# A three-layer graph attention kernel: the prologue works on pairs of tiles, VectorE takes Wh out of PSUM with the bias, and the adjacency is converted in plain order, nine units ahead

## The chip, the cores and the metric

One NeuronCore of a Trainium2 chip runs the whole program. The metric is the device time of one execution in microseconds, as the median of several runs. The core has five engines with their own instruction queues: TensorE (PE; its weight loads are shown as PEld), VectorE (DVE), ScalarE (ACT), GpSimd (POOL) and SyncE (SP), which here only issues transfers. They meet in semaphores alone.

## The reference

`x` is 4096 x 64 in float32, `adj` a 4096 x 4096 int32 matrix of zeros and ones. Three attention layers share this matrix. With `h = relu(layernorm(x))`:

```
Wh = h @ W                                  # 4096 x 64
e[i,j] = leaky_relu(u[i] + v[j] + c, alpha) # u, v: Wh times two vectors
att = softmax over j of e where adj[i,j] > 0
out = att @ Wh
```

Layer 0 (alpha 0.01, c = 0) adds a bias to `out` and adds that to `x`. Then `h = relu(layernorm(x))` again, and layers 1 and 2 (alpha 0.2) follow, each with `h = 0.2 x + 0.8 elu(att @ Wh)`. The three states of h, side by side, times `mlp_w` plus `mlp_b`, are added to x and are the output.

## The kernel before, in words

Leaky relu is piecewise linear, so exp(e[i,j]) is a product of a row term and a column term, with one pair of terms where u + v + c is negative and another where it is positive. The kernel therefore needs no exp per edge. For each row block it makes two 0/1 masks in fp8 (edge and negative, edge and positive) and multiplies them as weights with `Y`, the columns of Wh times exp(v) and times exp(alpha v), each split into three bf16 parts.

**Blocks, groups, units.** The 4096 rows i are eight blocks of 512 (`NB`; pair = b // 2, u = b % 2). The columns j are eight groups of 512 (`NG`). One block times one group is a unit: 64 units a layer. For a unit ScalarE writes four tiles of signs of u + v (`group_signs`, L731; in layers 1 and 2 VectorE makes one of the four). VectorE ands them with the edge bits (L1133, the negative mask, `neg_ready`) and xors to the positive mask (`positive`, L1113, `pos_ready`). TensorE then does 32 products (L507) and counts `bits_used`. Layer 0 has four slots for masks, and four for signs (`TSLOTS`).

**Adjacency in layer 0.** SyncE brings each unit as 1 MB of int32 into one of four stages (`STAGES`, L399), as soon as the unit four before is converted. A convert makes one bit per entry: VectorE's L818, or ScalarE's L694 (a Sign over the same 2048 elements) for i % 4 == 2. The two blocks of a pair have different bits of the same bytes, so the odd block's unit goes to `oddbits`, which has two places, and a join (L827, L830) ors it into `mask`. Before the change the units of the two blocks alternate: block 0 group 0, block 1 group 0, block 0 group 1 and so on. `AHEAD` = 14 units are converted before block 0; after that the loop on VectorE does unit 8b + g + 14 in group g of block b. Layers 1 and 2 read `mask` and no adjacency.

**Prologue.** Four quarters of x: VectorE takes the mean off (L845 to L847), ScalarE squares (L702), VectorE sums (L852), GpSimd makes the power -1/2 (L572, L574), VectorE scales (L858) into H. TensorE turns H tile by tile (L439) and projects it (L458); ScalarE copies hT with relu (L643), then v, u (L655) and Wh (L656) out of PSUM. Then for each group of columns m: q (L898 to L901), exponentials on ScalarE, product on VectorE (L911), high part as a cast on ScalarE (L683), rest on VectorE (L917), middle part on ScalarE (L688), low part on GpSimd (`low`, L586), and a rescale (L926) once the global maximum is known. Five groups (`EARLY`) are made ahead of block 0 and three in it. Two places of `yf` serve all of them, so product m waits for the low part of m - 2. The values u go through DRAM to be spread over the partitions.

**Inside a block.** The epilogue of the block before (`rows`, steps 0 to 8), the next h (`next_h`, L1073) and the take of its share of the output (L937) are put between the groups at written places. From block 3 on, ScalarE and VectorE also make a group of the next layer's Y: ScalarE's high part in group 2, VectorE's rest in group 4, ScalarE's middle part behind its own signs of group 5. ScalarE turns out hT in group 7 and Wh in group 0 of the next block. Every queue is in order; no planner moves anything.

Of the kernel before, what the change touches and what calls it, by code (L numbers as in the profile page):

```python
# [37 lines left out]
C = 64  # L38
# [33 lines left out]
AHEAD = 14  # L72
ACT_LATE = 2
# [14 lines left out]
def build(nc, x, adj, bias0, mlp_b, w, wT, a0, lT, attn, lin_b, mlp_w, u_rows, out):  # L88
# [3 lines left out]
    with ExitStack() as ctx:  # L92
# [76 lines left out]
        centred = sem("centred")  # L169
        squared = sem("squared")  # L170
# [94 lines left out]
        def squares(t):  # L265
            return mask[:, 2, :].bitcast(F32)[:, 0:T * C].rearrange("p (t c) -> p t c", t=T)[:, t, :]


        hT_first = mask[:, 3, :].bitcast(F32)[0:C, 0:N].rearrange("p (b w) -> p b w", b=NB)

        def made_of(layer, k, half):

            made = ps[:, k, 1:3, 0:2 * RW].rearrange("p b (i c) -> p b i c", i=2)
            if half is None:
                return made
            return made[:, half:half + 1] if layer < 0 else made[:, :, half:half + 1]

        def by_two(layer, ap, half):

            if layer < 0:  # L280
                return ap.rearrange("p (b i) c -> p b i c", i=2)
# [3 lines left out]
        def sum_rows(layer):  # L285
            return P if layer else C

        def turned_h(layer, pair, u):
            return hT_first[0:C, 2 * pair + u, :] if layer < 0 else hT[:, :]
# [22 lines left out]
        def group_of(i):  # L312

            return i // 16, i % 2, i % 16 // 2

        def by_act(i):
            return i % 4 == 2

        def wait_converted(eng, i):

            acts = (i + 2) // 4
# [5 lines left out]
        def wait_all_converted(eng):  # L327

            for i in range(NB * NG - STAGES, NB * NG):
                if i % 4 > 1:  # L330
                    wait_converted(eng, i)
# [48 lines left out]
        def _(sp):  # L380
            for n in range(QUARTERS):
                sp.dma_start(X[:, quarter(n), :], x_v[:, quarter(n), :]).then_inc(x_in[n], 16)
            for c in (slice(0, C), slice(C, P)):
                sp.dma_start(rhs[c, :, 0:C], w).then_inc(params_in, 16)
            sp.dma_start(wT_sb[:, :, :], wT).then_inc(params_in, 16)
            sp.dma_start(avu[:, 0, :], a0).then_inc(params_in, 16)
            sp.dma_start(lT_sb[:, :, :, :], lT).then_inc(params_in, 16)
            sp.dma_start(attn_sb[:, :], attn).then_inc(params_in, 16)
            sp.dma_start(linb_sb[:, :], lin_b).then_inc(params_in, 16)
            for c in (slice(0, C), slice(C, P)):  # L390
                sp.dma_start(rhs[c, :, C + 2:RW], mlp_w).then_inc(params_in, 16)
            sp.dma_start(bias_sb[:, :], bias0).then_inc(params_in, 16)
            sp.dma_start(mlpb_sb[:, :], mlp_b).then_inc(params_in, 16)
# [17 lines left out]
        def _(pe):  # L411
# [15 lines left out]
            def turn(layer, pair, u, half=None):  # L427
# [9 lines left out]
                if layer < 0:  # L437
                    for i in range(BT):
                        last = pe.transpose(bank(k, 0)[0:C, i * P:(i + 1) * P], H[:, (2 * pair + u) * BT + i, :], ident[:, :])  # L439
                else:  # L440
                    for i in range(BT // 2) if half is None else (half,):
                        h = hn[:, k, 2 * i:2 * i + 2, :].rearrange("p i c -> p (i c)")
                        last = pe.transpose(bank(k, 0)[:, i * P:(i + 1) * P], h, ident[:, :])  # L443
                last.then_inc(turned, 1)

            def project(layer, pair, u, half=None):
# [7 lines left out]
                for i in range(BT)[tt(half)]:  # L454
                    if layer < 0:
                        at = i % 2 * RW
                        h = turned_h(layer, pair, u)[:, i * P:(i + 1) * P]
                        last = pe.matmul(bank(k, 1 + i // 2)[:, at + cols.start:at + cols.stop], h, rhs[0:C, 0, cols], start=True, stop=True)  # L458
                    else:
                        at = i // 2 * RW  # L460
                        c = slice(i % 2 * C, i % 2 * C + C)
# [758 lines left out]
```

## Time and profile before

| | us |
|---|---|
| median of 3 runs (lowest, highest) | 740.07 (739.71, 741.35) |
| the profiled execution, its own time | 739.21 |
| its span, first to last instruction | 737.4 |
| TensorE busy | 608.9 (83%) |
| VectorE busy | 614.1 (83%) |
| ScalarE busy | 495.5 (67%) |
| GpSimd busy | 97.2 (13%) |

The profile is one execution. Busy times overlap, so they don't sum to the span; what matters is which engine is full in a stretch, and what an idle one waited for. A row of a timeline has start, duration, engine, line, operation, out<-in with shapes and the count of merged instructions, and in brackets the idle time ahead with what ended it.

### The profile page before, as it was taken

The numbers are of one execution on the slowest core, as the hardware profiler recorded it, in microseconds if no ns is written. First come the engines' busy times: TensorE is split into PE (matmuls) and PEld (weight loads), VectorE is DVE, ScalarE is ACT, GpSimd is POOL, SyncE is SP. The second block draws the span as 40 slices with busy tenths as digits, with TensorE's granted clock in tenths as the row PEclk, the third lists the DMA queues.
The fourth block names the chain that finished last, engine by engine and source line by source line (L and its number), as shares of the span: only waits on it lengthen the run. The fifth ranks groups of instructions, "written<-read, shape, count | busy, mean of one in ns | idle before, by whom it ended". The sixth has DMA issues, their size and how long they took to land.

```text
span 737.4 us, 16408 instructions
## 1 busy us (share of the span) xinstructions
PE 608.9 (83%) x6525; PEld 579.3 (79%) x6525; DVE 614.1 (83%) x1353; ACT 495.5 (67%) x879; POOL 97.2 (13%) x81
## 2 busy tenths in 40 slices
PE   2924579997887987576999999988489999999975
PEld 2714578887886976566999999987389999999965
DVE  5787899999999977399878999997499788877783
ACT  2648795997898995087377777783376866768640
POOL 2231511013021121114000111010020000000000
PEclk9999879999999999877999999999789999999999
DMA  6893688886966200000000000000001000000000
GB/s 251 317 406 142 253 288 312 331 326 239 357 267 257 102 3 16 1 1 22 9 17 16 15 7 11 16 1 16 1 2 29 22 24 2 22 24 24 9 1 15
DMA packets 16199, 76.96 MB, mean 104 GB/s; under 512 B 3002, under 2 KB 4346, under 8 KB 7930
## 3 DMA queue, kind: packets, MB, share of 16 engines
q1 hardware_dynamic: 12512, 69.56, 24.7%
q10 hardware_dynamic: 3610, 6.34, 2.9%
q8 instruction: 52, 0.85, 0.5%
q14 instruction: 25, 0.20, 0.1%
HBM read 74.79 MB, written 1.10 MB: 103 GB/s over the span
## 4 chain that ended last, share of the span: by engine, by line
PE 52%; DVE 22%; ACT 9%; issue 8%; POOL 4%; DMA 3%; SPq 1%; DVEq 0%; ACTq 0%; POOLq 0%
PE ps L507 49%; ACT signs L731 7%; DVE room L1133 3%; DMA room<-adj_dram 3%; DVE room L1113 3%; POOL small L574 2%; DVE S L1024 2%; PE ps L462 2%; DVE mask L818 1%; DVE hn L1073 1%; DVE num L1038 1%; DVE S L1029 1%; DVE yf L917 1%; DVE yf L911 1%; POOL Y L586 1%
## 5 line engine op out<-in xcount | busy, mean ns | idle before, releaser
L731 ACT ACTIVATE signs<-U,vc 128x512 int8<-128x512 f32 x640 | 402.5, 712 | 22.6 <-DMA U<-u_rows_dram 6.9
L507 PE MATMUL ps<-Y,room 128*128 128x195 bf16 x4096 | 372.5, 251 | 49.8 <-DVE room L1113 41.6
L507 PEld LDWEIGHTS ps<-Y,room 128*128 128x128 fp8e4 x4096 | 356.9, 99 | 61.5 <-issue 45.1
L1133 DVE SCALAR_TENSOR_TENSOR room<-mask,signs 128x512 uint32<-128x512 uint32 x192 | 137.7, 717 | 26.6 <-issue 23.3
L1113 DVE SCALAR_TENSOR_TENSOR room<-mask,room 128x512 uint32<-128x512 uint32 x192 | 138.5, 721 | 0.9
L507 PE MATMUL ps<-room 128*128 128x195 bf16 x1024 | 97.3, 256 | 9.2 <-DVE room L1113 5.4
L507 PEld LDWEIGHTS ps<-room 128*128 128x128 fp8e4 x1024 | 91.7, 101 | 12.1 <-issue 6.6
L507 PE MATMUL ps<-Yodd,room 128*128 128x195 bf16 x1024 | 91.2, 249 | 7.1 <-DVE room L1113 6.0
L507 PEld LDWEIGHTS ps<-Yodd,room 128*128 128x128 fp8e4 x1024 | 88.4, 98 | 8.4 <-issue 4.9
L1024 DVE TENSOR_REDUCE S<-ps 128x260 f32<-128x780 f32 (+1 forms) x54 | 44.9, 874 | 35.9 <-PE ps L507 35.9
L970 DVE TENSOR_SCALAR signs<-U,nvc 128x512 uint8<-128x512 f32 x128 | 64.8, 506 | 0.0
L586 POOL TENSOR_TENSOR Y<-yf,Y 128x520 bf16<-128x520 f32 x16 | 28.1, 1757 | 179.9 <-ACT Y L688 179.9
L643 ACT ACTIVATE hT<-ps 128x256 f32<-128x256 f32 (+1 forms) x27 | 9.5, 353 | 58.4 <-PE ps L443 58.4
L783 ACT ACTIVATE S<-S 128x256 f32<-128x256 f32 (+1 forms) x18 | 7.1, 396 | 61.4 <-DVE S L1045 61.4
L818 DVE TENSOR_SCALAR oddbits<-room 128x2048 uint8<-128x2048 int32 x32 | 40.2, 1257 | 4.1 <-DMA room<-adj_dram 4.1
L688 ACT CAST Y<-yf 128x520 bf16<-128x520 f32 x16 | 10.2, 634 | 38.9 <-DVE yf L917 38.9
L694 ACT ACTIVATE mask<-room,half_one 128x2048 int8<-128x2048 int32 x16 | 31.9, 1996 | 1.0 <-DMA room<-adj_dram 1.0
L598 POOL TENSOR_TENSOR yf<-Wh,bd 128x260 f32<-128x260 f32 x20 | 21.4, 1087 | 82.3 <-ACT bd L676 82.3
L443 PE MATMUL ps<-ident,hn 128*128 128x128 f32 x48 | 10.2, 283 | 20.0 <-DVE hn L1073 10.8
L572 POOL TENSOR_SCALAR small<-mv 128x4 f32<-128x4 f32 (+1 forms) x9 | 4.0, 445 | 157.3 <-DVE mv L1060 157.3
L458 PEld LDWEIGHTS ps<-rhs,mask 64*128 64x128 f32 x64 | 14.2, 325 | 12.4 <-ACT mask L643 10.5
L458 PE MATMUL ps<-rhs,mask 64*128 64x66 f32 x64 | 15.8, 425 | 9.4 <-ACT mask L643 9.4
(112 smaller groups left out, 427.4 us busy)
## 6 DMA issues: line engine op xcount, KB each, us to landing
room<-adj_dram SPq DMA_DIRECT2D x64, 1024.0 KB, 7.0
U<-u_rows_dram ACTq DMA_DIRECT2D x24, 256.0 KB, 3.2
X<-x_dram SPq DMA_DIRECT2D x4, 256.0 KB, 3.6
out_dram<-X SPq DMA_DIRECT2D x7, 128.0 KB, 3.1
out_dram<-X SPq DMA_DIRECT2D x2, 64.0 KB, 1.9
rhs<-w_dram SPq DMA_DIRECT2D x2, 48.0 KB, 3.5
rhs<-mlp_w_dram SPq DMA_DIRECT2D x2, 48.0 KB, 2.3
signs<-wT_dram SPq DMA_DIRECT2D x1, 48.0 KB, 2.9
```

The source lines that it names most:

```text
L458: last = pe.matmul(bank(k, 1 + i // 2)[:, at + cols.start:at + cols.stop], h, rhs[0:C, 0, cols], start=True, stop=True)
L462: last = pe.matmul(bank(k, 1 + i % 2)[:, at + cols.start:at + cols.stop], hT[c, i // 2 * P:(i // 2 + 1) * P], rhs[c, (layer + 1) % LAYERS, ...
L507: last = pe.matmul(bank(u, i)[:, k * PARTS * E1:(k + 1) * PARTS * E1], weights(s, which, jj, i), yhat(layer, j, k), start=(j == 0 and k == ...
L586: pool.tensor_tensor(parts(layer, m, 2), yf[:, m % 2, :, :, :], parts(layer, m, 1), ALU.subtract).then_inc(y_built, 1)
L598: last = pool.tensor_tensor(yf[:, m % 2, :, k, :], Wh[:, t, :], wide(bd[:, k, t], E1), ALU.mult)
L694: act.activation(edges(pair, g).bitcast(I8), stage(i % STAGES), ACT.Sign, bias=half_one[:, :], scale=-1.0).then_inc(stage_read_act, 1)
L731: last = act.activation(s8[:, jj * BW:(jj + 1) * BW], urow(layer, pair, u), ACT.Sign, bias=vc[:, j:j + 1])
L818: dve.tensor_scalar(to.bitcast(U8), stage(i % STAGES), 0.0, float(BIT[u]), ALU.is_gt, ALU.mult).then_inc(stage_read, 1)
L970: last = dve.tensor_scalar(s8[:, jj * BW:(jj + 1) * BW], urow(layer, pair, u), nvc[:, j:j + 1], float(BIT[0] | BIT[1]), ALU.is_lt, ALU.mult)
L1024: last = dve.tensor_reduce(S[:, t, k, :], ps[:, u, t, k * PARTS * E1:(k + 1) * PARTS * E1].rearrange("p t (q c) -> p t c q", q=PARTS), AX. ...
L1113: dve.scalar_tensor_tensor(out=slot(s, 1), in0=edges(pair, g), scalar=bit, in1=slot(s, 0), op0=ALU.bitwise_and, op1=ALU.bitwise_xor).then_ ...
L1133: dve.scalar_tensor_tensor(out=slot(s, 0), in0=edges(pair, g), scalar=bit, in1=signs[:, g % TSLOTS, :], op0=ALU.bitwise_and, op1=ALU.bitwi ...
```

## The change

The prologue is written anew. In short:

- ScalarE's queue issues six of the eleven parameter transfers, SyncE five.
- Mean and variance come from `bn_stats` and `bn_aggr` per tile on VectorE. Two quarters of H are made by ScalarE (one ACTIVATE a tile, with scale and bias per partition), two by VectorE.
- H is turned in pairs of tiles, as in later layers: two transposes a block instead of four. The projections read alternate halves of the partitions.
- `first_out` on VectorE takes u, v and Wh out of PSUM, and adds layer 0's bias to Wh. GpSimd's add of the bias to X (L606) goes; `mean` gets N times the bias.
- Units are converted in plain order, `AHEAD` is 9, and no join is made ahead. ScalarE converts units 2, 6, 8 and 12 of each 16 from unit 9 on: 13 of 64 instead of 16.
- ScalarE makes the signs of groups 0 and 1 in the prologue, and both batches of u are stored there.

```
-AHEAD = 14
-ACT_LATE = 2
+AHEAD = 9
+ACT_LATE = 1
+JOIN_LATE = 2
+SIGNS_AT, FIRST_SIGNS = (7, 8), 3
...
         def group_of(i):
-            return i // 16, i % 2, i % 16 // 2
+            return i // 16, i // NG % 2, i % NG
         def by_act(i):
-            return i % 4 == 2
+            return i >= AHEAD and i % 16 in (2, 6, 8, 12)
...
             def normalise(n):
+                act.wait_ge(shift_ready, n + 1)
+                for t in range(quarter(n).start, quarter(n).stop):
+                    last = act.activation(H[:, t, :], X[:, t, :], ACT.Identity, scale=small[:, 2, t:t + 1], bias=small[:, 3, t:t + 1])
+                last.then_inc(h_ready, NB // QUARTERS)
...
+            def moments(n):
+                t = range(quarter(n).start, quarter(n).stop)
+                dve.wait_ge(x_in[n], 16)
+                for i in t:
+                    last = dve.bn_stats(first_stats[:, i, :], X[:, i, :])
+                link(last)
+                for i in t:
+                    last = dve.bn_aggr(first_mv[:, i, :], first_stats[:, i, :])
+                last.then_inc(var_ready, 1)
...
+            moments(0)
+            moments(1)
+            shift(0)
...
+            moments(2)
+            shift(1)
...
+            moments(3)
...
+            normalise(2)
             convert(0)
+            normalise(3)
...
+            def first_out(pair, u):
+                b = 2 * pair + u
+                dve.wait_ge(projected, b + 1)
+                made = made_of(u, None)
+                dve.tensor_copy(by_two(tiles(vu, pair, u), None), made[:, :, :, C:C + 2]).then_inc(vu_ready, 1)
+                dve.tensor_copy(by_two(tiles(vc, pair, u).rearrange("p (t o) -> p t o", o=1), None), made[:, :, :, C:C + 1])
+                bias = bias_sb[:, :].rearrange("p (o c) -> p o c", o=1).broadcast_to([P, 2, C])
+                for k in range(2):
+                    last = dve.tensor_tensor(by_two(tiles(Wh, pair, u), None)[:, k, :, 0:C], made[:, k, :, 0:C], bias, ALU.add)
+                last.then_inc(wh_ready, 1)
+
+            for b in range(NB):
+                first_out(b // 2, b % 2)
+                if b < EARLY:
+                    q_of(0, b, b, b + 1)
+                if 0 <= b - 1 < EARLY:
+                    product(0, b - 1)
+                if 0 <= b - 2 < EARLY:
+                    rest(0, b - 2)
+                if b + 1 < AHEAD:
+                    convert(b + 1)
...
                         i = b * NG + g + AHEAD
-                        if layer == 0 and i % 2 == 0 and AHEAD < i <= NB * NG:
-                            join(i // 2 - 1)
+                        if layer == 0 and i - JOIN_LATE < NB * NG and (i - JOIN_LATE) // NG % 2:
+                            join(i - JOIN_LATE)
                         if layer == 0 and i < NB * NG and not by_act(i):
                             convert(i)
```

## Rows read from the trace of the kernel before

**Rows 1.** Windows up to block 3: length, busy by engine, TensorE clock, DMA share, GB/s.

```profile
0.00:62.55 62.55, 27.34 (x124) 21.91 (x124) 44.85 (x102) 28.32 (x67) 17.88 (x22) 1.00 0.85 329
62.55:103.26 40.71, 25.39 (x208) 23.51 (x209) 34.98 (x59) 34.86 (x52) 12.50 (x4) 0.79 0.50 183
103.26:156.43 53.17, 48.43 (x547) 45.84 (x545) 52.36 (x112) 43.77 (x73) 6.76 (x6) 1.00 0.88 324
156.43:184.85 28.42, 23.73 (x269) 22.35 (x267) 28.17 (x60) 23.19 (x40) 6.17 (x5) 1.00 0.73 272
```

**Rows 2.** VectorE in order of time, prologue and block 0.

```profile
4.08 0.69 DVE L845 TENSOR_REDUCE small<-X 128x8 f32<-128x512 f32 x1 [2.93 <-DMA X<-x_dram]
...
36.76 1.23 DVE L818 TENSOR_SCALAR oddbits<-room 128x2048 uint8<-128x2048 int32 x1 [3.07 <-DMA room<-adj_dram]
...
59.39 0.15 DVE L898 TENSOR_REDUCE vmax<-vu 128x1 f32<-128x12 f32 x1
...
61.88 0.76 DVE L926 TENSOR_SCALAR Y<-Y,factor 128x780 bf16<-128x780 bf16 x2
...
74.93 0.69 DVE L827 SCALAR_TENSOR_TENSOR mask<-mask,oddbits 128x512 uint32<-128x512 uint32 x1 [4.45 <-ACT mask L694]
...
87.33 2.61 DVE L926 TENSOR_SCALAR Y<-Y,factor 128x780 bf16<-128x780 bf16 x2
89.86 4.98 DVE L1133 SCALAR_TENSOR_TENSOR room<-mask,signs 128x512 uint32<-128x512 uint32 x1
```

**Rows 3.** GpSimd's groups by line and shape, up to 300 us: count, busy, mean ns, idle before.

```profile
L586 POOL TENSOR_TENSOR Y<-yf,Y 128x520 bf16<-128x520 f32 x8 | 16.1, 2015 | 49.0 <-ACT Y L688 49.0
...
L606 POOL TENSOR_TENSOR X<-X,bias_sb 128x2048 f32<-128x2048 f32 x1 | 4.6, 4623 | 0.0
```

**Rows 4.** VectorE's groups by line and shape, up to 300 us.

```profile
L818 DVE TENSOR_SCALAR oddbits<-room 128x2048 uint8<-128x2048 int32 x32 | 40.2, 1257 | 4.1 <-DMA room<-adj_dram 4.1
...
L911 DVE TENSOR_TENSOR yf<-Wh,bd 128x260 f32<-128x260 f32 x16 | 6.1, 420 | 2.2 <-POOL Y L586 2.2
L917 DVE TENSOR_TENSOR yf<-yf,Y 128x520 f32<-128x520 f32 x8 | 5.5, 690 | 0.0
...
L1056 DVE BATCH_NORM_STATS2 stats<-X 128x6 f32<-128x64 f32 x30 | 4.5, 211 | 0.1
...
L937 DVE TENSOR_TENSOR X<-X,ps 128x256 f32<-128x256 f32 x7 | 2.9, 410 | 0.0
L1060 DVE BATCH_NORM_AGGREGATE mv<-stats 128x2 f32<-128x6 f32 x30 | 2.9, 154 | 0.4
```

**Rows 5.** VectorE in order of time: rests of blocks 3, 4, 6; start of block 4.

```profile
173.18 0.69 DVE L917 TENSOR_TENSOR yf<-yf,Yodd 128x520 f32<-128x520 f32 x1
...
184.85 0.68 DVE L1133 SCALAR_TENSOR_TENSOR room<-mask,signs 128x512 uint32<-128x512 uint32 x1
...
187.75 0.69 DVE L1133 SCALAR_TENSOR_TENSOR room<-mask,signs 128x512 uint32<-128x512 uint32 x1 [0.69 <-issue]
...
202.37 0.69 DVE L917 TENSOR_TENSOR yf<-yf,Yodd 128x520 f32<-128x520 f32 x1
...
257.92 0.69 DVE L917 TENSOR_TENSOR yf<-yf,Yodd 128x520 f32<-128x520 f32 x1
```

**Rows 6.** ScalarE in order of time, end of block 3.

```profile
176.90 1.99 ACT L694 ACTIVATE mask<-room,half_one 128x2048 int8<-128x2048 int32 x1
...
181.24 0.28 ACT L675 ACTIVATE bd<-vu,qln 128x4 f32<-128x4 f32 x1
181.43 0.28 ACT L676 ACTIVATE bd<-vu,qln 128x4 f32<-128x4 f32 x1
...
181.97 2.55 ACT L731 ACTIVATE signs<-U,vc 128x512 int8<-128x512 f32 x4
```

**Rows 7.** TensorE in order of time, first products of block 0.

```profile
64.06 4.93 PE L507 MATMUL ps<-Y,room 128*128 128x195 bf16 x32 [3.26 <-DVE room L1113]
...
68.94 2.90 PE L507 MATMUL ps<-Y,room 128*128 128x195 bf16 x32
```

More of the change, by code:

```diff
@@ L436, in turn @@
                 pe.sem_inc(pe_passed, 1)
[L437 to L443, printed above, removed]
+                h4 = tiles(H, pair, u) if layer < 0 else hn[:, k, :, :]
+                for i in range(BT // 2) if half is None else (half,):
+                    h = h4[:, 2 * i:2 * i + 2, :].rearrange("p i c -> p (i c)")
+                    last = pe.transpose(bank(k, 0)[:, i * P:(i + 1) * P], h, ident[:, :])
                 last.then_inc(turned, 1)
@@ L669, in fetch, with group_signs @@
                               ).then_inc(u_in[n % URING], 16)
+            def group_signs(pair, u, g, layer):
+                first = isinstance(pair, int) and (pair, u) == (0, 0)
+                if not layer and first:
+                    act.wait_ge(wh_ready, g + 1)
+                if not (first and g < TSLOTS and layer == 0):
+                    act.wait_ge(neg_ready, unit(layer, pair, u, g) - TSLOTS + 1)
+                act.sem_inc(act_passed, 1)
+                s8 = signs[:, g % TSLOTS, :].bitcast(I8)
+                for jj in range((FIRST_TILES if first else ACT_TILES)[layer]):
+                    j = g * GT + jj
+                    last = act.activation(s8[:, jj * BW:(jj + 1) * BW], urow(layer, pair, u), ACT.Sign, bias=vc[:, j:j + 1])
+                last.then_inc(act_signs, 1)
             def exps(layer, col, m0, m1):
@@ L714, in _ @@
                 if 0 <= b - 3 < EARLY:
-                    exps(0, b - 3, b - 3, b - 2)
+                    high(0, b - 3)
                 if 0 <= b - 4 < EARLY:
-                    high(0, b - 4)
-                if 0 <= b - 5 < EARLY:
-                    mid(0, b - 5)
-            mid(0, EARLY - 1)
+                    mid(0, b - 4)
+                if b in SIGNS_AT:
+                    act.wait_ge(u_in[0], 16)
+                    group_signs(0, 0, SIGNS_AT.index(b), 0)
             for layer in range(LAYERS):
-                def group_signs(pair, u, g, layer=layer):
-                    first = isinstance(pair, int) and (pair, u) == (0, 0)
-                    if not (first and g < TSLOTS and layer == 0):
-                        act.wait_ge(neg_ready, unit(layer, pair, u, g) - TSLOTS + 1)
-                    act.sem_inc(act_passed, 1)
-                    s8 = signs[:, g % TSLOTS, :].bitcast(I8)
-                    for jj in range((FIRST_TILES if first else ACT_TILES)[layer]):
-                        j = g * GT + jj
-                        last = act.activation(s8[:, jj * BW:(jj + 1) * BW], urow(layer, pair, u), ACT.Sign, bias=vc[:, j:j + 1])
-                    last.then_inc(act_signs, 1)
-                act.wait_ge(u_in[layer * NB % URING], 16 * (layer * NB // URING + 1))
-                act.wait_ge(vc_ready, layer + 1)
-                group_signs(0, 0, 0)
-                exps(layer, EARLY, EARLY, NG)
-                group_signs(0, 0, 1)
@@ new lines, in _ @@
+                act.wait_ge(u_in[layer * NB % URING], 16 * (layer * NB // URING + 1))
+                if layer:
+                    act.wait_ge(vc_ready, layer)
+                if layer:
+                    group_signs(0, 0, 0, layer)
+                else:
+                    copy_first_u(1)
+                exps(layer, EARLY, EARLY, NG)
+                if layer:
+                    group_signs(0, 0, 1, layer)
+                else:
+                    store_u(0, 1)
+                    for g in range(len(SIGNS_AT), FIRST_SIGNS):
+                        group_signs(0, 0, g, 0)
+                    fetch(1)
@@ L761, in signs_of @@
                             convert(i)
-                        if b == 0 and g == 4:
+                        if b == 0 and layer and g == 4:
                             store_u(layer, 1)
@@ L1160, in bits @@
                             sum_of_h()
-                        if b == 0 and g == 2:
+                        if b == 0 and layer and g == 2:
                             copy_u(layer, 1)
```

230 lines of the change are left out of this document (99 added, 131 removed).

## The prediction, made before the changed kernel was run

> **What bounds the kernel now.** Read the windows first [rows 1]. Up to 62.55 us, where VectorE makes the first product weights, VectorE is busy 44.9 of 62.6 us, TensorE 27.3, ScalarE 28.3, while DMA moves 329 GB/s. No engine is full: this is a chain with transfers inside it. Block 0 then takes 40.7 us, blocks 1 and 2 together 53.2, block 3 28.4, and in these VectorE is busy 35.0, 52.4 and 28.2 us: from block 1 on VectorE is the bound of layer 0. TensorE's share of a block is 24.2 us or less. Next, VectorE's own order of time [rows 2] shows what it waits for: x until 4.08; an adjacency transfer, 3.07 us, at 36.76; ScalarE's converted unit, 4.45 us, at 74.93. The rows at 87.33 and 89.86 are no waits but slow instructions: 2.61 and 4.98 us for work that takes 0.76 (x2, 61.88) and about 0.68. They lie on GpSimd's bias add over X, 4.62 us [rows 3].
>
> One reading rule: consecutive starts on VectorE lie about 0.09 us closer than the durations (87.33 + 2.61 against a next start of 89.86), so a duration less 0.09 is what the engine pays.
>
> **Prologue, part by part.** Now all 14 units that run ahead are converted and seven joins made before block 0. Afterwards nine units (AHEAD 14 to 9), no join. Adjacency is fetched in plain order, so these nine are all of block 0 and one more, and not half of two blocks.
>
> VectorE's new list up to its loop over eight blocks: from 4.1, four times moments, each 8 statistics at 0.211 - 0.09 and 8 aggregations at 0.154 - 0.09 [rows 4], with a link 1.8 us, together 7.2; weight preparation and its copies 0.9 (as now); two shifts 0.2; two normalise of 512 elements in two steps, 2.7 by the 128x520 row (0.690 less 0.09, twice, and a link); one convert 1.257 - 0.09 or about 1.14; waits for GpSimd's power and TensorE's preparation 0.8. Sum 13.0: the loop starts at 17.1. The six parameter transfers that ScalarE's queue now issues in parallel let the preparation start before VectorE needs it; if they delay x, the whole list moves by up to 1 us.
>
> In the loop: eight first_out, five q steps at 0.52 (four short links, 59.39 to 59.90 is one), five products 0.68 (2 x 0.42 less overlap), five rests 0.60, eight converts 1.14. first_out isn't in the trace: two copies of 4 to 8 elements and two adds of 128 elements out of PSUM. The nearest row is one add of 256 elements out of PSUM, 0.41. Lower end 0.45 (two halves of it and nothing more), upper 1.0 (two full ones and two short copies); I take 0.65, nearer the lower, since two adds have the elements of that one. Sum 5.2 + 2.6 + 3.4 + 3.0 + 9.1 = 23.3. Product m+2 needs GpSimd's low part of m: ScalarE's cast and then 2.0 us [rows 3], while VectorE has only a convert, a first_out and a q step (2.3) to do: three waits, 0.5 to 1.0 each, 2.1 in all; bounds 0 and 5. Loop end 42.5. From the last q step to the rescale now takes 61.88 - 59.39 = 2.5, with the maximum ahead 2.6; vc and nvc, 2 us on this path now, are gone. Rescale 0 starts at 45.2 instead of 61.88: 16.7 earlier.
>
> What hides the rest: ScalarE has 16 normalise steps (two quarters). Two tiny ACTIVATEs with one pointer lie 0.19 apart and 512-element ones 0.61 ([rows 6]: 181.24 and 181.43; four in 2.55), so 64 elements give 0.24, 1.9 us a quarter; block 0's h is turned and projected by about 16, ahead of VectorE at 17.1. The Trainium skill ("ScalarE: Activation LUTs", What ACT_TABLE_LOAD costs) says that each [128,1] pointer operand adds about 93 ns, and these have two. By it a quarter would take some 2.7 us (an estimate from that page), the projection would be ready near 17.5, and the sum would be 0.5 longer; no row here has two pointers. Transfers: at the mean 329 GB/s of [rows 1] a 1.05 MB unit takes 3.2 us, nine 29, from about 6 us on: 35, and VectorE asks for the last at 41. TensorE loses half of its turns and isn't asked for more.
>
> **Block 0.** 40.7 us, less the 4.45 wait, less 1.9 + 4.3 of the collision (bias add gone; the bias sits in Wh, and one instruction on `mean` is the same length), less 0.2 for copy_u, plus one convert (1.14) and four joins (0.61 each, 74.93 less overlap), less half of the 1.1 wait for GpSimd: 33.0; I add 0.9 for the low part of group 5 now arriving just behind product 7, so 33.9. Block 1 starts at 79.1, not 103.26: 24.1 earlier. ScalarE converts unit 12 behind the signs of group 6, but its cast of part 6 waits for VectorE's group 3 anyway, and the join in group 5 comes some 4 us after: no wait.
>
> **Blocks 1 to 6.** Counting i = 8b + g + 9: an even block has 7 VectorE converts and 7 joins, an odd one 5 and 1; now each has 6 and 4. So even blocks gain 2.9 us of VectorE work, odd ones lose 2.9. Blocks 1 and 2 together therefore keep their 53.2 us of VectorE pace, 2.9 shorter and 2.9 longer (TensorE's 24.2 may lag in block 1, into its four-slot ring); I add 0.8 for ScalarE, which turns block 1's h late: 54.0. Block 3 starts 23.3 earlier, and reaches its rest unchanged in length.
>
> Here the step that I take for decisive. From block 3 on ScalarE's cast in group 5 waits for VectorE's rest of group 4. Call the rest's end t (173.79, [rows 5]). ScalarE then does cast, signs, convert, signs, exps, turn, and ends the next block's first signs at 184.5 = t + 10.7 [rows 6]; VectorE came at 184.85, t + 11.1, so nothing waited. After the change an odd block has two converts and three joins fewer on VectorE behind t: it comes at about t + 7.8 and waits 3 us for the same signs. ScalarE's next convert, now at g = 0 (unit 8 of 16) instead of g = 2, puts 1.9 us [rows 6] ahead of group 1's signs: ready at t + 15.5, where VectorE would be at 14.1. From there to the next rest 202.98 - 187.75 = 15.2 now, with two more joins 16.4. Odd to even: 31.9 instead of 29.2. Even to odd VectorE binds again, 29.4. So from the rest of block 3 to that of block 6: 31.9 + 29.4 + 31.9 = 93.2, now 258.5 - 173.8 = 84.7 [rows 5]; 8.5 lost (block 6, now nearly free of converts, gets six). In block 7 the chain starts at that rest again; one join and a later start cost 0.7.
>
> **Sum.** 23.3 - 8.5 - 0.7 = 14.1 us earlier at the end of layer 0. Layers 1 and 2 have the same instructions, so it stays. Profiled execution 739.2, so 725.1; the shown median is 0.9 above it: 726.0.
>
> **Rivals.** *ScalarE's order does no harm* (its lead lets VectorE run through): the 8.5 becomes 4.4, the added work of block 6 alone, and block 1 to 3 their 0.8: about 720 down to 717. For it: ScalarE is idle 5 us in block 3 [rows 1]; against it: the cast ties it to VectorE once per block.
>
> *The prologue gives back less*: first_out at 1.0, low parts 1 us later each, a transfer wait like the 3.07 us one, x late: 2.8 + 3 + 3 + 1, of which ScalarE's own lag hides some: 733. For it speaks that the loop is new; against it that transfers have 6 us to spare.
>
> *TensorE's clock turns it slower.* The first 32 products (one unit) took 4.93 us, the next 32, after work without a pause, 2.90 [rows 7]: half clock (1.2 GHz) and full (2.4). The new prologue gives TensorE less to do, and VectorE's groups are 4.2 us apart, so at full clock it would idle a third of block 0. If it stayed at 1.2 GHz through blocks 0 to 2, 24 x 4.93 = 118 us from 47 on end at 165; VectorE can lead by four groups and starts block 3 at about 157, where it is now 156.4, and ScalarE's 8.5 and 0.7 come on top: 750. It decides from about two blocks at half clock. Against it: 4.93 exceeds 4.2, so a slow TensorE is a busy one, and busy it got faster, at 68.94. The Trainium skill ("TensorE: Matmul & The Clock Gate", Part 1: The HAM clock gate) has it that "the default state is throttled, and activity releases the throttle": an idle prologue costs the first groups, not three blocks; these rows agree.
>
> *Nothing gained*: some transfer or release paces all of layer 0. The DMA share of 0.73 to 0.88 in blocks 1 to 3 [rows 1] leaves room. 740.
>
> **Numbers.** Forecast 0.50 (own range 721 to 731), order harmless 0.25, prologue weaker 0.15, nothing 0.04, slower 0.06. The range 713 to 735 leaves out about 2 in 10: the two last cases and the tails of the others. It has in it the ends of first_out (-1.6, +2.8), of the low-part waits (-2.1, +2.9) and of ScalarE's chain (-8, +2). A measurement tells 0.2% (1.5 us) from no change; so faster 0.90, same 0.04, slower 0.06.
>
> **What will show it.** Right: first rescale near 45; block 1 near 79; no slow L1133 by GpSimd; VectorE idle before the first signs-and-mask step of even blocks 4 and 6 by 3 us, released by ScalarE; blocks 4 and 6 over 30 us, odd ones shorter. Wrong: waits for adj_dram in the loop (transfer), a rescale after 50 (prologue), half clock beyond the first groups, or VectorE without pauses in blocks 3 to 6 (order harmless).

## The result and the profile after

The changed kernel takes 733.53 us (median of four runs, 732.84 to 734.13), the kernel before 740.11 in the same comparison. The ratio is 0.9908, 95% interval 0.9891 to 0.9925: faster by 0.9%, 6.6 us. The forecast was 726.0, thus 14.1 us less; not half of that came. The profiled execution took 733.95 us with a span of 732.0, where before it was 739.2 and 737.4.

The windows of the changed kernel, cut where a block's first mask step starts, answer to [rows 1]. The columns are the same: stretch, its length, busy time with instruction count of PE, PEld, DVE, ACT and POOL, then TensorE's clock, DMA share and GB/s. The windows are the prologue and then blocks 0 to 6; the fifth and seventh are blocks 3 and 5.

```profile
0.00:46.33 46.33, 18.27 (x109) 13.40 (x109) 37.13 (x168) 26.04 (x69) 16.09 (x22) 1.00 0.89 318
46.33:82.16 35.83, 24.33 (x226) 22.41 (x226) 34.02 (x64) 29.03 (x45) 6.72 (x3) 0.90 0.64 230
82.16:105.81 23.65, 20.89 (x234) 19.64 (x234) 22.54 (x50) 16.97 (x27) 1.79 (x2) 1.00 0.91 330
105.81:138.07 32.26, 27.99 (x300) 26.47 (x298) 30.27 (x64) 27.23 (x48) 5.48 (x4) 0.95 0.80 294
138.07:166.29 28.22, 23.20 (x259) 21.47 (x257) 25.16 (x56) 22.34 (x37) 4.67 (x5) 1.00 0.83 294
166.29:200.38 34.09, 27.08 (x271) 25.14 (x269) 31.54 (x64) 27.63 (x47) 5.72 (x5) 0.90 0.74 269
200.38:228.60 28.22, 23.62 (x267) 22.20 (x265) 25.17 (x56) 23.94 (x39) 4.68 (x5) 1.00 0.83 297
228.60:261.55 32.95, 25.79 (x257) 23.93 (x255) 30.41 (x63) 26.45 (x45) 5.71 (x5) 0.90 0.41 148
```

What to see: VectorE is asked for the first mask step after 46.3 us instead of 62.55, with a DMA share of 0.89, so the prologue is now nearer to its transfers, though none of VectorE's waits there names an adjacency transfer. Block 0 is 4.9 us shorter. Behind it the pattern is even long, odd short: 32.3, 28.2, 34.1, 28.2, 33.0. In each of blocks 2 to 6 VectorE has 2.0 to 3.1 us in which it is not busy; in block 3 before it had 0.25. Something else paces it again.

VectorE in order of time, changed kernel: two waits ahead of the loop, the first first_out, a wait in the loop, the last convert of the prologue, the first rescale; then a join and a long convert of block 0, the waits around the start of block 4 (166.29), and a wait in block 7. Columns: start, duration, engine, line, operation, count, idle time before it and its releaser.

```profile
9.85 0.47 DVE L888 TENSOR_SCALAR signs<-ones,linb_sb 32x128 f32<-32x128 f32 x2 [1.09 <-DMA bias_sb<-bias_dram]
...
15.68 0.69 DVE L880 TENSOR_TENSOR H<-H,small 128x512 f32<-128x512 f32 x1 [0.52 <-ACT H L706]
...
18.97 0.16 DVE L952 COPY vu<-ps 128x8 f32<-128x8 f32 x1
...
19.11 0.48 DVE L956 TENSOR_TENSOR Wh<-ps,bias_sb 128x128 f32<-128x128 f32 x2
19.51 0.15 DVE L906 TENSOR_REDUCE vmax<-vu 128x1 f32<-128x4 f32 x1
...
35.88 0.77 DVE L919 TENSOR_TENSOR yf<-Wh,bd 128x260 f32<-128x260 f32 x2 [0.56 <-POOL Y L571]
...
41.56 1.65 DVE L832 TENSOR_SCALAR oddbits<-room 128x2048 uint8<-128x2048 int32 x1
...
45.66 0.76 DVE L934 TENSOR_SCALAR Y<-Y,factor 128x780 bf16<-128x780 bf16 x2
...
61.22 0.68 DVE L847 TENSOR_TENSOR mask<-mask,oddbits 128x512 uint32<-128x512 uint32 x1
...
66.96 1.97 DVE L832 TENSOR_SCALAR oddbits<-room 128x2048 uint8<-128x2048 int32 x1
...
163.11 0.69 DVE L1153 SCALAR_TENSOR_TENSOR room<-mask,signs 128x512 uint32<-128x512 uint32 x1 [1.01 <-issue]
...
166.29 0.69 DVE L1153 SCALAR_TENSOR_TENSOR room<-mask,signs 128x512 uint32<-128x512 uint32 x1 [1.47 <-ACT signs L663]
...
170.96 0.69 DVE L1153 SCALAR_TENSOR_TENSOR room<-mask,signs 128x512 uint32<-128x512 uint32 x1 [1.91 <-issue]
171.57 0.69 DVE L844 SCALAR_TENSOR_TENSOR mask<-oddbits,mask 128x512 uint32<-128x512 uint32 x1
172.36 1.23 DVE L832 TENSOR_SCALAR oddbits<-room 128x2048 uint8<-128x2048 int32 x1
...
266.41 1.85 DVE L1045 TENSOR_REDUCE S<-ps 128x260 f32<-128x780 f32 x2 [1.18 <-PE ps L494]
```

GpSimd in the same view, the low parts that lie on the join at 61.22 and on the convert at 66.96:

```profile
60.78 2.72 POOL L571 TENSOR_TENSOR Y<-yf,Y 128x520 bf16<-128x520 f32 x1 [18.66 <-ACT Y L683]
65.73 2.12 POOL L571 TENSOR_TENSOR Y<-yf,Y 128x520 bf16<-128x520 f32 x1 [2.23 <-ACT Y L683]
```

ScalarE in the same view: the normalise steps of the prologue, then the end of block 3 and the start of block 4, as in [rows 6].

```profile
10.14 5.41 ACT L706 ACTIVATE H<-X,small 128x64 f32<-128x64 f32 x16
...
155.59 0.64 ACT L683 CAST Yodd<-yf 128x520 bf16<-128x520 f32 x1 [5.88 <-DVE yf L925]
156.13 2.55 ACT L663 ACTIVATE signs<-U,vc 128x512 int8<-128x512 f32 x4
158.58 1.99 ACT L692 ACTIVATE mask<-room,half_one 128x2048 int8<-128x2048 int32 x1
160.47 2.55 ACT L663 ACTIVATE signs<-U,vc 128x512 int8<-128x512 f32 x4
...
163.66 2.55 ACT L663 ACTIVATE signs<-U,vc 128x512 int8<-128x512 f32 x4
166.11 1.99 ACT L692 ACTIVATE oddbits<-room,half_one 128x2048 int8<-128x2048 int32 x1
...
168.31 5.01 ACT L663 ACTIVATE signs<-U,vc 128x512 int8<-128x512 f32 x8
```

This is the chain that the prediction described: ScalarE sits 5.88 us idle until VectorE's rest of block 3 gives it the cast at 155.59. From there signs, convert, signs, signs, convert, signs follow nearly without a gap. VectorE's three waits (1.01, 1.47, 1.91) end each with the end of a signs step: 160.47 + 2.55 is 163.02, 163.66 + 2.55 is 166.21, and of the eight steps from 168.31 the first four are done near 170.8. "Issue" at 163.11 and 170.96 is thus the same wait as the named one. The three recur one pair later (225.41, 228.60, 233.27).

TensorE's first products, changed kernel, answer to [rows 7]:

```profile
47.84 4.40 PE L494 MATMUL ps<-Y,room 128*128 128x195 bf16 x32 [3.16 <-DVE room L1133]
53.97 2.90 PE L494 MATMUL ps<-Y,room 128*128 128x195 bf16 x32 [1.72 <-issue]
```

### The profile page after: what moved, and what is told of

It is laid out like the page before. It is cut to its first block, busy times and chain, and to the rows that moved or that the text cites. A ratio compares the mean times of both kernels' runs of the same rounds, so it can differ in the third digit from the quotient of the medians.

```text
span 732.0 us, 16435 instructions
## 1 busy us (share of the span) xinstructions
PE 605.0 (83%) x6509; PEld 574.7 (79%) x6509; DVE 612.5 (84%) x1430; ACT 489.7 (67%) x874; POOL 87.0 (12%) x80
## 4 chain that ended last, share of the span: by engine, by line
PE 52%; DVE 26%; issue 9%; ACT 9%; POOL 2%; DMA 1%; SPq 1%; DVEq 0%; ACTq 0%; POOLq 0%
PE ps L494 49%; ACT signs L663 7%; DVE room L1133 4%; DVE room L1153 3%; DVE mask L832 3%; DVE S L1045 2%; PE ps L444 2%; DVE yf L925 1%; DVE yf L919 1%; DVE num L1059 1%; DVE S L1050 1%; POOL Y L571 1%; DVE oddbits L832 1%; POOL small L559 1%; PE ps L430 1%
## 5 line engine op out<-in xcount | busy, mean ns | idle before, releaser
L494 PE MATMUL ps<-Y,room 128*128 128x195 bf16 x4096 | 379.2, 254 | 52.9 <-DVE room L1133 45.4
L494 PEld LDWEIGHTS ps<-Y,room 128*128 128x128 fp8e4 x4096 | 361.4, 100 | 66.7 <-issue 49.1
L1153 DVE SCALAR_TENSOR_TENSOR room<-mask,signs 128x512 uint32<-128x512 uint32 x192 | 133.6, 696 | 32.8 <-issue 27.6
L494 PE MATMUL ps<-room 128*128 128x195 bf16 x1024 | 95.2, 252 | 10.6 <-DVE room L1133 5.4
L494 PEld LDWEIGHTS ps<-room 128*128 128x128 fp8e4 x1024 | 90.1, 99 | 12.9 <-issue 8.0
L571 POOL TENSOR_TENSOR Y<-yf,Y 128x520 bf16<-128x520 f32 x16 | 25.4, 1585 | 173.2 <-ACT Y L683 173.2
L832 DVE TENSOR_SCALAR oddbits<-room 128x2048 uint8<-128x2048 int32 x25 | 34.7, 1390 | 2.1
L832 DVE TENSOR_SCALAR mask<-room 128x2048 uint8<-128x2048 int32 x26 | 31.6, 1217 | 0.0
L430 PE MATMUL ps<-ident,hn 128*128 128x128 f32 x48 | 10.3, 285 | 21.2 <-DVE hn L1093 11.6
L430 PEld LDWEIGHTS ps<-ident,hn 128*128 128x128 f32 x48 | 5.6, 143 | 22.9 <-issue 22.9
L945 DVE TENSOR_TENSOR X<-X,ps 128x256 f32<-128x256 f32 (+1 forms) x27 | 10.4, 385 | 15.5 <-ACT Wh L637 8.9
```

Source lines behind the costliest of these rows:

```text
L494: last = pe.matmul(bank(u, i)[:, k * PARTS * E1:(k + 1) * PARTS * E1], weights(s, which, jj, i), yhat(layer, j, k), start=(j == 0 and k == ...
L571: pool.tensor_tensor(parts(layer, m, 2), yf[:, m % 2, :, :, :], parts(layer, m, 1), ALU.subtract).then_inc(y_built, 1)
L832: dve.tensor_scalar(to.bitcast(U8), stage(i % STAGES), 0.0, float(BIT[u]), ALU.is_gt, ALU.mult).then_inc(stage_read, 1)
L945: dve.tensor_tensor(x4, x4, made, ALU.add).then_inc(x_added, 1)
L1153: dve.scalar_tensor_tensor(out=slot(s, 0), in0=edges(pair, g), scalar=bit, in1=signs[:, g % TSLOTS, :], op0=ALU.bitwise_and, op1=ALU.bitwi ...
```

## The experiments

Two numbers of each profile tell most: where the first rescale starts, and how long it takes from there to the first mask step of layer 1. What lies behind that point is the same in all of them: span less start of layer 1 is 420.4 to 421.1 us (before 737.4 - 316.67 = 420.7, changed 732.0 - 310.88 = 421.1).

```
kernel                          rescale   to layer 1   layer 1 at   median   ratio, 95% interval
before                           61.88      254.8        316.67     740.11
changed                          45.66      265.2        310.88     733.53   0.9891 to 0.9925
e1  before, no bias add          62.16      251.5        313.62     735.68   0.9916 to 0.9962
e2  unit order alone             54.49      271.6        326.10     746.61   1.0057 to 1.0100
e3  prologue alone               61.45      250.1        311.52     734.23   0.9885 to 0.9941
e12 prologue, old order, 10      53.68      253.6        307.28     729.53   0.9838 to 0.9875
e14 e12, ScalarE units moved     51.68      257.7        309.42     730.66   0.9850 to 0.9895
e4  ScalarE units 2,4,10,12      45.64      252.4        298.08     720.61   0.9721 to 0.9752
e8  ScalarE units 2,4,9,11       45.55      255.5        301.03     722.23   0.9721 to 0.9771
e5  joins apart from converts    45.82      261.7        307.52     728.87   0.9812 to 0.9859
e10 quarter low parts            44.35      261.1        305.42     728.81   0.9815 to 0.9853
e9  e5 and units 3,5,10,12       45.79      256.7        302.45     724.14   0.9742 to 0.9788
e13 e5 and units 2,4,9,11        45.22      252.1        297.30     720.42   0.9718 to 0.9750
```

Medians of before in the same comparisons are 739.80 to 741.14. Edits of e4, e5, e8, e9, e10 and e13 are against the changed kernel. Three runs leave something out of the result: e1 the bias, e4 a masking (below), e10 three quarters of some low parts.

**The bias add by itself (e1).** Edit of the kernel before:

```
-                if layer == 0:
-                    pool.wait_ge(params_in, 16 * 11)
-                    pool.tensor_tensor(X[:, :, :], X[:, :, :], all_tiles(bias_sb), ALU.add).then_inc(x_biased, 1)
```

> The kernel before without GpSimd's add of layer 0's bias to X (the bias is left out of the result; nothing else is changed). Theory (collision): the add stretched a rescale by 1.9 us and a mask step by 4.3 us on the engine that bounds block 0, so some 6 us go: 734. Rival (covered): the slow instructions only replaced waits for ScalarE or TensorE that come up now: 739 to 740.

Block 0 took 36.4 us instead of 40.7, and the time fell by 4.3, between the 6 of the theory and the nothing of its rival; layer 1 starts 3.1 earlier. VectorE of this kernel in order of time, where [rows 2] has its two slow rows:

```profile
87.60 2.62 DVE L923 TENSOR_SCALAR Y<-Y,factor 128x780 bf16<-128x780 bf16 x2
90.14 0.68 DVE L1129 SCALAR_TENSOR_TENSOR room<-mask,signs 128x512 uint32<-128x512 uint32 x1
```

The mask step is back from 4.98 to 0.68, and the rescale is still slow at 2.62. So the bias add cost 4.3, and the other 1.9 that the prediction booked on it belongs to something else. GpSimd's low part, 3.33 us, runs from 85.34 to 88.67 here, and it ran from 85.08 to 88.41 before, ahead of the bias add at 89.67; the slow rescale lies on it in both.

**The two halves of the change (e2, e3).** e2 leaves the prologue as it was and takes the order, AHEAD 9, the new ScalarE units and joins. e3 takes the new prologue and keeps the old order:

```
-            return i // 16, i // NG % 2, i % NG
+            return i // 16, i % 2, i % 16 // 2
-            return i >= AHEAD and i % 16 in (2, 6, 8, 12)
+            return i % 4 == 2
-AHEAD = 9
+AHEAD = 14
```

> The prologue of before, with the plain order of units, nine ahead, ScalarE's new set of units and the joins two behind. Theory A (the new order costs what it moves): block 0 starts 8 to 11 us earlier, since 2 converts, 7 joins and the 5 us of transfer waits go from the prologue, and blocks 0 to 7 take 12 to 14 us more: 741 to 744, slower than before. Rival B (the order is what brings the gain of the change, by its shorter prologue): 733 to 736.

> The rebuilt prologue with the old alternating order, 14 units ahead, seven joins made ahead, ScalarE's old set (every fourth unit). Theory A: the first rescale comes some 7 us later than in the changed kernel (two converts more, seven joins), at 52 to 54, and the blocks after it are those of before without the collision and without its 10 us of later losses: 724 to 728, faster than the changed kernel. Rival B (transfers hold the prologue: 14 units at 3.2 us each and four stages): rescale at 57 or later, 731 to 734.

VectorE of e3 in order of time, its waits before the first rescale (a third one of 1.46 us at 40.54 is left out) and the one in block 0:

```profile
27.04 0.69 DVE L839 SCALAR_TENSOR_TENSOR mask<-mask,oddbits 128x512 uint32<-128x512 uint32 x1 [1.46 <-ACT mask L688]
...
34.37 1.23 DVE L830 TENSOR_SCALAR oddbits<-room 128x2048 uint8<-128x2048 int32 x1 [2.57 <-DMA room<-adj_dram]
...
49.12 1.23 DVE L830 TENSOR_SCALAR oddbits<-room 128x2048 uint8<-128x2048 int32 x1 [3.81 <-DMA room<-adj_dram]
...
54.77 0.69 DVE L839 SCALAR_TENSOR_TENSOR mask<-mask,oddbits 128x512 uint32<-128x512 uint32 x1 [1.46 <-ACT mask L688]
...
74.03 0.69 DVE L839 SCALAR_TENSOR_TENSOR mask<-mask,oddbits 128x512 uint32<-128x512 uint32 x1 [3.96 <-ACT mask L688]
```

Fourteen alternating units hold the new prologue back, 6.4 us by transfers and 4.4 by ScalarE's converts, and its first rescale comes only 0.4 us earlier than before. Theory A (the prologue brings most of its gain without the order) falls, rival B holds: of the 5.2 us by which e3 is ahead at layer 1, e1 accounts for 3.1 to 4.3 by the bias add and the rescale for 0.4; the rest was not followed. The order alone brings the rescale 7.4 us earlier and then loses 16.8 on the way to layer 1, and ends slower than before, above the 741 to 744 of its theory, which had 12 to 14 us lost behind. The two together bring 16.2 where each alone brings 0.4 and 7.4.

**A middle way (e12, e14).** e12 is e3 with AHEAD 10, and ScalarE converting two units in the prologue; e14 takes those two away and puts ScalarE's units elsewhere in the blocks. Its edit against e12:

```
-            return i % 4 == 2
+            return i >= AHEAD and i % 8 in (2, 4)
```

> The rebuilt prologue with the old alternating order as in the run with the prologue alone, but ten units ahead and five joins made ahead, not 14 and seven. Theory A (what held the prologue of 14 units were its units: three VectorE waits of 1.5 us for ScalarE's converts and 6.4 us for transfers, beside the work): the first rescale comes near 52, not 61.5; block 6 then has three converts and two joins more, 4.6 us, and block 0 keeps its wait for ScalarE's unit: 727 to 730. Rival (the alternating order itself holds the prologue): rescale at 57 or later, 734 or more.

> The run with ten units ahead in the old order, with ScalarE's units 2 and 4 of each 8 from unit 10 on, so that it converts none in the prologue and stands in groups 2 and 4 of every block. VectorE has two converts more ahead of block 0 and loses the waits for ScalarE: rescale near 50 to 52. Theory A (VectorE's work, spread evenly, is then the only bound): 719 to 723. Rival (joins of ScalarE's units wait, as in block 0 now): 726 or more.

With four units and two joins fewer ahead of block 0 and the order unchanged, e12's first rescale comes 7.8 us earlier than e3's: it was the number of units that held e3's prologue, and not their order. e12 keeps 8.2 us of the 16.2 and needs 253.6 from there to layer 1, 3.5 more than e3 and 11.6 less than the changed kernel; it beats that by 4 us. e14 gained 2 more in the prologue and lost 4 behind, against its theory A of 719 to 723. VectorE of e14 in order of time: two waits of block 0.

```profile
63.27 0.69 DVE L837 SCALAR_TENSOR_TENSOR mask<-mask,oddbits 128x512 uint32<-128x512 uint32 x1 [2.97 <-ACT mask L688]
...
74.46 0.69 DVE L837 SCALAR_TENSOR_TENSOR mask<-mask,oddbits 128x512 uint32<-128x512 uint32 x1 [1.85 <-ACT mask L688]
```

A unit of ScalarE's that is joined soon after it is converted makes VectorE wait for it. In the plain order a unit of an even block has eight groups until its partner comes; one of an odd block is still joined a group or two later.

**ScalarE's units (e4, e8).** One line of by_act; e8 has (2, 4, 9, 11) in the same place:

```
-            return i >= AHEAD and i % 16 in (2, 6, 8, 12)
+            return i >= AHEAD and i % 16 in (2, 4, 10, 12)
```

> The changed kernel with ScalarE converting units 2, 4, 10 and 12 of each 16, not 2, 6, 8 and 12, so that its converts stand in groups 2 and 4 of every block, ahead of its wait for VectorE's rest, and none in groups 6 or 0. Theory A (ScalarE's order): the waits of 1.0, 1.5 and 1.9 us at the ends of blocks 3 and 5 go, 4.4 each, and 1.2 in block 2: 724 to 728. Rival (VectorE's work in even blocks is the bound by itself, and ScalarE then waits for joins): 731 to 733.

> The changed kernel with ScalarE's units 2, 4, 9 and 11 of each 16. Unlike the set 2, 4, 10, 12 it never gives ScalarE both units of one join; like it, no convert stands between ScalarE's wait for the rest and the next block's second signs. Theory A (place of ScalarE's converts): the VectorE waits of 4.4 us in blocks 4 and 6 and 1.2 in block 2 are gone and VectorE has one or two converts fewer: 719 to 723. Rival (the gain of 13 us of the earlier set came from its joins or from its one convert fewer): 728 or more.

In e4 both units of two joins per pair come from ScalarE; the join has a place for one masking only and lets the odd unit's bits through unmasked, so this run leaves that masking out. To mask both would take a second instruction, by estimate 0.60 us in each of six joins (two in each pair from the second on), 3.6 in all. e8 computes everything. Their windows from the rest of block 3 on, in three blocks each, same columns as above:

```profile
150.98:179.78 28.80, 23.54 (x269) 22.40 (x267) 28.33 (x61) 25.83 (x42) 5.71 (x6) 1.00 0.83 294
179.78:208.56 28.78, 25.05 (x269) 23.43 (x267) 28.39 (x60) 25.84 (x42) 5.71 (x6) 0.94 0.86 305
208.56:237.37 28.81, 23.54 (x269) 22.41 (x267) 28.34 (x61) 25.84 (x42) 5.73 (x6) 1.00 0.74 267
```

```profile
151.74:180.88 29.14, 23.70 (x269) 22.39 (x267) 28.53 (x60) 25.72 (x42) 5.74 (x6) 1.00 0.86 308
180.88:209.67 28.79, 25.16 (x269) 23.70 (x267) 28.40 (x61) 25.84 (x42) 5.80 (x5) 0.94 0.84 293
209.67:240.27 30.60, 24.88 (x269) 23.38 (x267) 28.76 (x60) 25.84 (x42) 7.48 (x7) 0.94 0.70 256
```

In e4 VectorE is busy all but 0.4 to 0.5 us of each, and the 32.5, 29.8, 32.5 of the changed kernel are 28.8 three times. e8 has 29.1, 28.8 and 30.6; in the last VectorE waits 1.32 us for GpSimd's power (212.82). ScalarE is busy 25.7 to 25.8 us in each. In order of time on e4's ScalarE the cast at 151.09 is followed by eight signs (5.00 us) with no convert among them. ScalarE converts 14 units where it converted 13, so 1.1 us of either gain is one convert fewer on VectorE. What held the changed kernel was their place: one in group 6 of an odd block and one in group 0 of the next, both behind the cast for which ScalarE waits on VectorE. Moving them, that convert included, is worth 9.9 us at layer 1 in e8 and 12.8 in e4, which has the masking left out. From the rest of block 3 to that of block 6 it is 6.3 and 8.4, ahead of block 3 it is 2.7 and 3.5. e8 landed where its theory had it, e4 below the 724 to 728 of its own.

**Converts, joins and GpSimd (e5, e10).** e5 makes a join one unit earlier and behind the positive mask step, so that it no longer stands right ahead of a convert into the same half of oddbits. e10 makes GpSimd's low parts of layer 0 and of the groups of layer 1 that are made in it for one tile of a group instead of four. The edit of e5:

```
-JOIN_LATE = 2
+JOIN_LATE = 1
...
-                        if layer == 0 and i - JOIN_LATE < NB * NG and (i - JOIN_LATE) // NG % 2:
-                            join(i - JOIN_LATE)
...
                         if not start:
                             positive(g)
+                        if layer == 0 and i - JOIN_LATE < NB * NG and (i - JOIN_LATE) // NG % 2:
+                            join(i - JOIN_LATE)
```

> The changed kernel with each join one unit earlier (one behind the convert) and issued behind the positive mask, so that no convert into oddbits follows at once the join that it waits for. Theory A (the join's completion costs 0.19 us of VectorE in 20 places of blocks 0, 2, 4 and 6): 3 to 4 us less, 729.5 to 730.5. Rival (the pause is a wait that another takes over, since these blocks wait for ScalarE at their start anyway): 732.5 to 733.5.

> The changed kernel with GpSimd's low parts of layer 0, and of groups 0 to 3 of layer 1, a quarter of their size (three of four tiles' low parts are left at zero). Theory A (VectorE's converts, two places at a time, collide with GpSimd's low part: 8 converts took 1.45 to 1.98 instead of 1.22, 4.2 us in all, of which 1.5 in block 0, and product 7 waits 1.1 for it): 3 to 5 us less, 728.5 to 730.5. Rival (off the path): 732.5 to 733.5.

The convert at 172.36 above starts 0.10 us after the end of the join at 171.57, where consecutive instructions otherwise start 0.09 before the end of the one ahead: a pause of 0.19. It waits by a semaphore (`edges_ready`) for the join, which reads the buffer that it overwrites. There are twenty such places, 3.7 us, in blocks 0, 2, 4 and 6, and none before. Six further converts stand right behind a join but write into `mask` and wait for no join; they start 0.08 to 0.09 before its end. Eight converts are long (1.45 to 1.98 instead of 1.22, 4.15 us together), before there were four, 1.7 us together. The one at 66.96 begins while a GpSimd instruction runs and ends 1.1 us after it: 65.73 + 2.12 = 67.85 and 66.96 + 1.97 = 68.93. In e5 no join stands ahead of a convert, and one long convert is left, 41.72 with 1.65; in e10 four are left with 1.0 us together. By the medians either edit is worth 4.7 us. In the traces e5 reaches layer 1 3.4 us earlier, and e10 5.5, of which 1.3 lie ahead of the first rescale. The Trainium skill ("SBUF — State Buffer", SBUF: two separate sides) calls the port pair shared by VectorE and GpSimd "an exclusive lock, not a bandwidth split"; the rows agree, since the convert that began 0.89 us before GpSimd's end is 0.75 longer, and the 4.98 us mask step of [rows 2] ends 0.5 behind the bias add.

Counting the converts alone misleads, however. Take every VectorE instruction from the first rescale to layer 1 that is at least 0.2 us longer than the same operation and shape usually is. The kernel before has 11 with 9.9 us too much, the changed one 12 with 5.6, e5 12 with 5.8, e10 8 with 2.8. So e5 took no collision away: they moved to mask steps, joins and rescales, and its gain from the first rescale to layer 1, 3.5 us, is about that of the pauses. e10's, behind the rescale, is the collisions and a shorter wait for a low part. And not every overlap lengthens VectorE's instruction: the join at 61.22 took its usual 0.68 under the low part of 60.78, and that low part took 2.72 us where the one at 40.99 took 1.14.

VectorE of e5 in order of time, two of the places to which the collisions moved and two waits for ScalarE:

```profile
68.31 1.35 DVE L844 SCALAR_TENSOR_TENSOR mask<-oddbits,mask 128x512 uint32<-128x512 uint32 x1 [0.19 <-ACT oddbits L692]
...
73.81 1.63 DVE L934 TENSOR_SCALAR Y<-Y,factor 128x780 bf16<-128x780 bf16 x2
...
161.12 0.69 DVE L1153 SCALAR_TENSOR_TENSOR room<-mask,signs 128x512 uint32<-128x512 uint32 x1 [1.01 <-issue]
...
164.31 0.69 DVE L1153 SCALAR_TENSOR_TENSOR room<-mask,signs 128x512 uint32<-128x512 uint32 x1 [1.47 <-ACT signs L663]
```

These two waits are as long as in the changed kernel. The third is 1.31 us instead of 1.91, and that in block 2 is 0.61 instead of 1.21, as the join that now stands ahead of them fills 0.60 of each. The two causes are thus nearly separate.

**Both (e9, e13).** e9 adds to e5 the units 3, 5, 10, 12 and ACT_LATE 0; e13 adds to e5 the units of e8.

> Both edits: joins behind the positive mask, and ScalarE's units 3, 5, 10 and 12 of each 16 with no lateness, which stand in its groups 2 and 4 of odd and 1 and 3 of even blocks. If the two costs add up: 716 to 719. If VectorE's pauses behind joins were already hidden once ScalarE is out of the way: 720 to 722.

> The changed kernel with ScalarE's units 2, 4, 9 and 11 of each 16 and each join one unit earlier, behind the positive mask. If the pauses behind joins and the collisions with GpSimd still lie on VectorE's path once ScalarE's place is mended: 3 to 5 us under the run with that set alone, 717 to 720. If ScalarE then waits for joins and VectorE for ScalarE, as in the run with units 3, 5, 10 and 12: 722 to 725.

e9 fell short of e8, and of both its own ranges: with units converted a group earlier and elsewhere, waits of 0.62 and 1.0 us stand in each of blocks 2, 4 and 6. e13 computes everything and is the fastest full kernel, 720.42 us, 2.7% below the kernel before and 13 us below the changed one. Against e8 the intervals overlap; in the profiles it is 3.7 us ahead at layer 1. Its 720.4 lies just above the 717 to 720 expected, and 1.8 under e8 where 3 to 5 were expected. VectorE of e13 in order of time, its only long convert and a new wait in block 0:

```profile
41.12 1.65 DVE L832 TENSOR_SCALAR oddbits<-room 128x2048 uint8<-128x2048 int32 x1
...
53.28 0.69 DVE L844 SCALAR_TENSOR_TENSOR mask<-oddbits,mask 128x512 uint32<-128x512 uint32 x1 [1.18 <-ACT oddbits L692]
```

The pauses (3.7 us) are gone, and the new wait takes 1.2 of it back. The long converts are gone by name only: instructions longer than usual, counted as above, are 15 with 7.6 us in e8 and 14 with 7.1 in e13. In e13 they are mask steps, joins and rescales, the longest a rescale of 2.51 us (68.91) where 0.76 is usual.

## Why the prediction was right and wrong

The direction was right, and so was the wait that was taken for decisive; the size was not. By its own steps, in microseconds of VectorE's time, where a plus is time lost against the forecast:

- *Prologue*, rescale forecast at 45.2, was 45.66: +0.5. That it came so close is partly luck, as two misses cancel. The loop was to start at 17.1 and started at 18.97: x came 0.5 later than before, and VectorE waited 2.7 us and not 0.8, of it 1.09 for a parameter transfer (9.85) and 0.52 for ScalarE's normalise (15.68). In the loop the waits for GpSimd's low parts were one of 0.56 (35.88) where 2.1 was taken, and first_out took 0.54 from start to start (18.97 to 19.51) where 0.65 was taken. ScalarE's normalise steps took 0.34 each (5.41 for 16), not 0.24: the price worked out from one-pointer rows was low. The sentence of the Trainium skill ("ScalarE: Activation LUTs", What ACT_TABLE_LOAD costs) that each pointer operand adds about 93 ns fits these rows.
- *The sum itself*: +0.7. The 33.9 for block 0 is worked out from 40.7, which counts from the first mask step, but is added to the time of the first rescale. The two rescales between them take 0.67 us (45.66 to 46.33). By its own terms the forecast was 13.4 to 13.5 us, not 14.1.
- *Block 0*, forecast 33.9 from its first mask step, was 35.83: +1.9. It left out five pauses behind joins (0.9) and two long converts that meet GpSimd (1.5), and took the wait for GpSimd some 0.4 too long. It also put 1.9 us on the bias add that e1 shows to be a low part's; that slow rescale went too, but its like came back on the converts.
- *Blocks 1 and 2*, forecast 54.0, were 55.9: +1.9. In it lie a wait of 1.01 us for GpSimd's power (100.32), one of 1.21 for ScalarE in block 2 (109.78) and five pauses (0.9), where the forecast took VectorE's pace as kept and added 0.8.
- *Block 3 start to its rest* was to be unchanged, and is: 17.40 against 17.36.
- *Rests of block 3 to 6*, forecast 31.9, 29.4, 31.9, were 32.5, 29.8, 32.5: +1.6. The wait for ScalarE's signs stood where it was said, in the steps that were named, and with its size: 1.01 + 1.47 + 1.91 is 4.4 a pair, 3 + 1.4 was forecast. The 1.6 are eight pauses (1.5).
- *Rest of block 6 to layer 1*, forecast 58.8 (now 58.1 and 0.7), was 60.6: +1.8. Behind that rest stand two converts and four joins of block 6 (250.89 to 262.83) where before there were none, some 4.7 us; the forecast booked one join. Waits of 3.6 us that stood there before fell to 1.2, which hid part of it; at 266.41 VectorE waits 1.18 for TensorE's last products of block 6.

Together 8.4: 14.1 becomes 5.8, which is 316.67 less 310.88, up to rounding. The failing step is thus the term for VectorE's own work behind the rescale: it counted converts and joins by number and duration, and took a convert to cost the same wherever it stands. Twenty pauses cost 3.7 us, as e5 shows. And 6.2 us of slow instructions were booked as gone, of which 4.3 went (9.9 to 5.6 by the count above); e1 and e10 show that GpSimd's low parts make them too. The other 2.8 are the prologue, the slip in the sum, and waits and work that were placed wrong.

"ScalarE's order costs" was right in cause. Of its 8.5 the prediction took 4.4 for the added work of block 6, which leaves 4.1 for ScalarE; moving its converts gave back 6.3 (e8) to 8.4 us (e4) in that stretch, and 2.7 to 3.5 more ahead of block 3, where only 0.8 was booked.

Of the rivals, *order harmless* falls by e4 and e8. *The prologue gives back less* named 733, near the time, but by another cause: the prologue gave all but 0.5 of what it should. *TensorE's clock turns it slower* falls, since from the first rescale to block 7 no wait of VectorE's of half a microsecond or more is for TensorE. Its reading of the first 32 products as half clock (1.2 GHz) is not borne out, though: they took 4.93 us before and 4.40 in the changed kernel, the next 32 took 2.90, and the granted clock reads 1.00 over all of them (64.06 to 72.00 before, 47.80 to 56.90 in the changed kernel). So the rows agree with what the prediction says there of an idle prologue in their durations alone. The clock was lower later in block 0: 0.66 from 65 to 75 us, where 64 products took 8.14 us after a pause of 3.93 (69.64). The rival's 750 was also too high by its own terms, as with four slots VectorE could have started block 3 near 150 and not 157 (47 + 21 x 4.93). *Nothing gained* falls too; e3 shows a prologue that transfers and ScalarE do hold, with fourteen alternating units.

## What to carry to other kernels

A unit of work that is moved keeps its duration only if nothing stands close ahead of it that it depends on and nothing else is on its port: look at the neighbours in the new order, not only at the count. Whether a collision is gone is read from all instructions of the engine, since one that leaves the converts can turn up on a mask step. An engine that waits once per block for the bound engine has no lead behind that wait, whatever its busy share; work that can go anywhere belongs ahead of it. And two halves of a change can be worth little or less than nothing alone (0.4 and 7.4 us ahead of block 0) and 16.2 together, so that the halves have to be read at the same point of the trace.

## What was not expected of the hardware

A convert that waits by a semaphore for the instruction just ahead of it, on one and the same engine, starts 0.10 us after that one's end and not 0.09 before it: 0.19 us each, twenty times. Some VectorE instructions that begin under a GpSimd TENSOR_TENSOR are longer by about what is left of it: 1.97 instead of 1.22 us with 0.89 left, 4.98 instead of 0.68 with 4.4 left. Others keep their length and GpSimd's grows, 2.72 instead of 1.14 us. In the pair at 65.73 and 66.96 VectorE's instructions follow without a gap until 66.85, then comes the pause of 0.1 us ahead of the convert, and GpSimd ends 1.0 us after 66.85: it looks as if GpSimd got its turn in the pause, which no run tested. An ACTIVATE of 64 columns with two pointer operands took 0.34 us.
